# Initial loads in another order, with semaphores of their own, on an eight-core macaron block

### Which function is being tuned?

```python
x = x + 0.5 * ffn(layernorm(x))      # "ffn" is itself a stack of 6 layers, below
x = x + attn(layernorm(x))           # one plain softmax attention, 128 wide
x = x + 0.5 * ffn(layernorm(x))

def ffn(x):                          # x: (4, 512, 128)
    for i in range(6):
        x = attn_layer(shift_tokens(x)) + x   # 16 heads of 64, window 32, rotary q and k,
                                              # q and k normalised and scaled, softmax(8 q k), @ V @ Wo
        x = ffn_layer(shift_tokens(x)) + x    # layer norm, W1, a * gelu(gate), W2
    return x

def shift_tokens(t):                 # the second half of the features comes from the token before
    a, s = split(t, 2, -1)
    s = pad(s, one token in front)[:, :-1]
    return concatenate([a, s], -1)
```

### What was edited?

SyncE issues the loads in another order: after X and the selector, the first group's query and key weights, four small constants, the second group's, the first half of the rotary tables' tokens, the masks, the other weights of the first layer, the second half of the rotary tables, and the weights of the plain attention. The masks are staged in the buffer of heads_out instead of in V. consts_in counts the four small constants alone; masks, rotary halves and attention weights have semaphores of their own, and each is waited for where it is first read. The waits for the fills with zeros move to their first readers as well. ScalarE splits one part of the weights, then the input, then the other five parts; VectorE does the low part of the input ahead of the casts.

```diff
-        mask_in = v_flat[:, 0:MASKS, :]
+        mask_in = heads_out[:].rearrange("p i s -> p (i s)").rearrange("p (i s) -> p i s", s=S)[:, 0:MASKS, :]
...
-        STATES, CONSTS, CASTS, CONSTS_SET, CLEARED = 2 * 16, 7 * 16, 5, 4, 3
+        STATES, CONSTS, CASTS, CONSTS_SET, CLEARED = 2 * 16, 4 * 16, 5, 4, 3
...
             for dst, src in ((X[:], x_t), (row_sel[:].rearrange("p q m -> p (q m)"), spread_sel)):
                 sp.dma_start(dst, src).then_inc(state_in, 16)
-            for dst, src in ((vecs[:], vec), (head_sel[:], sel), (identity[:], ident), (mask_in, mask),
-                             (role[:], roles), (attn_w[:].rearrange("p a m -> p (a m)"), a_w)):
+            load_layer(0, 0)
+            for dst, src in ((identity[:], ident), (head_sel[:], sel), (vecs[:], vec), (role[:], roles)):
                 sp.dma_start(dst, src).then_inc(consts_in, 16)
-            sp.dma_start(rotary[:], rot).then_inc(consts_in, 16)
-            for part in (0, 1, V_LOAD, 2, 3, O_LOAD, UP_LOAD, DOWN_LOAD):
+            load_layer(0, 1)
+            sp.dma_start(rotary[:, :, 0:CT], rot[:, :, 0:CT]).then_inc(rot_half_in[0], 16)
+            sp.dma_start(mask_in, mask).then_inc(masks_in, 16)
+            for part in (V_LOAD, 2, 3, O_LOAD, UP_LOAD, DOWN_LOAD):
                 load_layer(0, part)
+            sp.dma_start(rotary[:, :, CT:S], rot[:, :, CT:S]).then_inc(rot_half_in[1], 16)
+            sp.dma_start(attn_w[:].rearrange("p a m -> p (a m)"), a_w).then_inc(attn_w_in, 16)
...
             layer_norm(0)            # TensorE
             pe.wait_ge(consts_in, CONSTS)
-            pe.wait_ge(consts_cast, CASTS)
-            pe.wait_ge(cleared, CLEARED)
             emit(body, 0)
...
             layer_norm(0)            # ScalarE
-            act.wait_ge(consts_in, CONSTS)
-            for part in SPLIT_ORDER:
-                split_high(0, part)
+            split_high(0, SPLIT_ORDER[0])
             act.wait_ge(n_done, 1)
             shift_in(0)
-            act.wait_ge(cleared, CLEARED)
+            for part in SPLIT_ORDER[1:]:
+                split_high(0, part)
+            act.wait_ge(consts_in, CONSTS)
             emit(body, 0)
...
             layer_norm(0)            # VectorE
+            low_input(0)
             dve.wait_ge(consts_in, CONSTS)
             v.tensor_copy(identity16[:], identity[:]).then_inc(consts_cast, 1)
+            dve.wait_ge(masks_in, 16)
             v.tensor_copy(mask16[:], mask_in).then_inc(consts_cast, 1)
...
-            dve.wait_ge(cleared, CLEARED)
             emit(body, 0)
...
             for buf in (khat, band, band_past):    # GpSimd
                 nc.gpsimd.memset(buf[:], 0.0).then_inc(cleared, 1)
-            pool.wait_ge(cleared, CLEARED)
             for part in SPLIT_ORDER:
                 split_low(0, part)
```

More of the change, by code:

```diff
@@ L255, in macaron @@
         wo_in, wff_in = ([sem(f"{w}_in{side}") for side in range(2)] for w in ("wo", "wff"))
-        rot_in = sem("rot_in")
+        rot_in, rot_half_in = sem("rot_in"), [sem(f"rot_half_in{i}") for i in range(2)]
+        masks_in, attn_w_in = sem("masks_in"), sem("attn_w_in")
         past_in = [sem(f"past_in{g}") for g in range(GROUPS)]
@@ L447, in attention @@
                 z = Z[:, 1:1 + S]
+                pe.wait_ge(attn_w_in, 16)
                 mm(psum[:, 0, :], wk_, z, start=True, stop=True).then_inc(a_k, 1)
@@ L541, in mask_scores @@
                 m = w // GROUPS
+                if w < 2:
+                    pe.wait_ge(consts_cast, CASTS)
                 need(pe, shifted, w - 1)
@@ L567, in heads @@
                 m, gw = divmod(w, GROUPS)
+                if w == 0:
+                    pe.wait_ge(cleared, CLEARED)
                 pe.wait_ge(placed, 2 * (w + 1))
@@ L604, in centre @@
                 t, col, before = TOK[m], CORE_COL[m], Z_mid[:, START[m]:START[m] + TOK[m]]
+                if m == 0:
+                    pe.wait_ge(consts_cast, CASTS)
                 pe.wait_ge(z_mid_set, m + 1)
@@ L815, in place_own @@
                 m = w // GROUPS
+                if w == 0:
+                    act.wait_ge(cleared, CLEARED)
                 act.wait_ge(transposed, w + 1)
@@ L1029, in layer_norm, with next_low_input @@
                 v.tensor_tensor(Z[:, 1:1 + S], N_centred, psum[:, 1, :], ALU.mult).then_inc(n_done, 1)
+            def next_low_input(n):
+                if n:
+                    low_input(n)
             def low_input(n):
@@ L1111, in terms @@
                 n = w // GROUPS
+                if n < 2 and w % GROUPS == 0:
+                    dve.wait_ge(rot_half_in[n], 16)
                 at = slice(START[n], START[n] + TOK[n])
@@ L1146, in place_keys @@
                 m, gw = divmod(w, GROUPS)
+                if w == 0:
+                    dve.wait_ge(cleared, CLEARED)
                 dve.wait_ge(k_norm, w + 1)
@@ L1288, in body @@
                 step(finish, n - 1)
-                step(low_input, n + 1)
+                step(next_low_input, n + 1)
                 unit(place_own, u + 1)
             layer_norm(0)
+            low_input(0)
             dve.wait_ge(consts_in, CONSTS)
             v.tensor_copy(identity16[:], identity[:]).then_inc(consts_cast, 1)
+            dve.wait_ge(masks_in, 16)
             v.tensor_copy(mask16[:], mask_in).then_inc(consts_cast, 1)
```

### What does the profiler show before the change?

The page is one execution under the profiler, slowest core; times in us unless marked ns, Lnnn a source line. Parts: engine busy times, 40 slices in busy tenths (PEclk is TensorE's granted clock), DMA queues, the critical chain, the costliest instruction groups (busy, mean ns, idle before and its releaser), DMA issues.

```text
span 1064.3 us, 30572 instructions; the slowest of 8 cores (1054.5 to 1064.3 us)
## 1 busy us (share of the span) xinstructions
PE 946.5 (89%) x11104; PEld 715.8 (67%) x11104; DVE 824.3 (77%) x2053; ACT 843.0 (79%) x1936; POOL 487.3 (46%) x463
## 2 busy tenths in 40 slices
PE   2889999999999999999877679999999999999995
PEld 1667767777777677777654457777767777777674
DVE  2788888888888889888724497787877987878782
ACT  2588898989888989889832368888879888888874
POOL 5454636545545545454500154444534544544330
PEclk9999999999999999999988789999989999999896
DMA  8310130040041022022200040040130220310100
GB/s 244 93 29 3 36 87 2 2 119 4 3 102 20 2 63 61 2 61 62 81 1 1 0 116 7 2 121 2 51 72 2 61 62 2 102 21 2 17 7 8
DMA packets 65475, 46.10 MB, mean 43 GB/s; under 512 B 52016, under 2 KB 53808, under 8 KB 65072
## 3 DMA queue, kind: packets, MB, share of 16 engines
q1 hardware_dynamic: 65328, 44.15, 16.3%
HBM read 37.67 MB, written 0.18 MB: 36 GB/s over the span
## 4 chain that ended last, share of the span: by engine, by line
PE 63%; ACT 11%; issue 11%; DVE 11%; DMA 1%; POOL 1%; SPq 1%; DVEq 0%; ACTq 0%; POOLq 0%
PE psum L559 13%; PE psum L597 6%; PE psum L423 6%; PE psum L584 5%; PE psum L433 5%; PE psum L483 4%; PE psum L639 4%; PE psum L486 4%; PE psum L484 3%; ACT squares L854 3%; PE psum L666 2%; PE psum L517 2%; ACT band L835 2%; DVE q_terms L1115 2%; DMA wqk<-w_qk_dram 1%
## 5 line engine op out<-in xcount | busy, mean ns | idle before, releaser
L1351 POOL TENSOR_TENSOR probs<-probs,inv_sum 128x512 f32<-128x512 f32 (+1 forms) x96 | 89.8, 935 | 331.8 <-DVE inv_sum L1076 331.8
L559 PE MATMUL psum<-khat,q_rotated 128*32 128x256 f32 x2608 | 169.0, 389 | 11.8 <-issue 11.8
L483 PE MATMUL psum<-xs,wqk_split 128*128 128x256 f32 (+2 forms) x384 | 123.8, 322 | 28.2 <-ACT xs L784 21.3
L1359 POOL TENSOR_TENSOR k_rotated<-k_terms 128x512 f32<-128x512 f32 (+2 forms) x96 | 107.0, 1115 | 78.3 <-DVE k_terms L1115 78.3
L1366 POOL TENSOR_TENSOR q_rotated<-q_terms 128x512 f32<-128x512 f32 (+2 forms) x96 | 106.9, 1113 | 69.2 <-DVE q_terms L1115 68.9
L559 PEld LDWEIGHTS psum<-khat,q_rotated 128*32 128x32 f32 x2608 | 82.5, 111 | 71.2 <-issue 30.6
L1115 DVE SCALAR_TENSOR_TENSOR k_terms<-psum,vecs,rotary 128x512 f32<-128x512 f32 (+2 forms) x192 | 118.0, 656 | 4.1 <-ACT squares L854 3.9
L1344 POOL TENSOR_TENSOR probs<-probs,inv_q 128x512 f32<-128x512 f32 (+1 forms) x96 | 89.8, 935 | 66.7 <-DVE probs L1106 66.0
L1115 DVE SCALAR_TENSOR_TENSOR q_terms<-psum,vecs,rotary 128x512 f32<-128x512 f32 (+2 forms) x192 | 117.9, 655 | 0.0
L486 PE MATMUL psum<-xs,wqk_split 128*128 128x256 f32 (+2 forms) x384 | 113.1, 294 | 5.3 <-DVE xs L1037 5.3
L820 ACT ACTIVATE band<-probs_t 32x256 f32<-32x256 f32 (+1 forms) x288 | 109.4, 380 | 9.6 <-DVE probs_t L1085 5.5
(11 more groups left out here) (136 smaller groups left out, 2052.5 us busy)
## 6 DMA issues: line engine op xcount, KB each, us to landing
wqk<-w_qk_dram SPq DMA_DIRECT2D x48, 256.0 KB, 5.9
wv<-w_v_dram SPq DMA_DIRECT2D x12, 512.0 KB, 6.0
wo<-w_o_dram SPq DMA_DIRECT2D x12, 512.0 KB, 4.9
khat<-khat SPq DMA_DIRECT2D x48, 128.0 KB, 3.2
rotary<-rot_dram SPq DMA_DIRECT2D x2, 2048.0 KB, 12.1
w<-w_dram SPq DMA_DIRECT2D x12, 341.0 KB, 5.5
w<-w_dram SPq DMA_DIRECT2D x12, 192.0 KB, 6.0
V<-mask_dram SPq DMA_DIRECT2D x1, 768.0 KB, 6.2
```

The costliest lines, as they stand in the source:

```text
L483: mm(out, high, xs[:, 0, 0:TOK[n]], start=True, stop=False)
L559: last = mm(bank[WIN * q:WIN * (q + 1), j * width:(j + 1) * width], qr[:, ab, WIN * i:WIN * (i + 1)], khat[:, gw, ab, :, WIN * i:WIN * (i ...
```

### How fast was the old version?

| what | before |
|---|---|
| time, median of 3 runs | 1065.83 us (1064.83 to 1066.74) |
| span of the profiled execution (core 4, the slowest) | 1064.3 us |
| spans of the eight cores | 1054.5 us (core 7) to 1064.3 us (core 4) |
| mean granted TensorE clock, core 7 and core 4 | 0.958 and 0.951 of full speed |
| busy: TensorE matmul, ScalarE, VectorE, GpSimd | 89%, 79%, 77%, 46% |
| chain that ended last, by engine | TensorE 63%, ScalarE 11%, VectorE 11%, DMA 1% |
| TensorE's idle time ahead of its first projection matmul | 12.29 us |

### Did it help?

Change in run time: -0.8%.

The changed kernel took 1056.93 us, the median of 4 runs (1056.42 to 1057.75). The kernel before took 1065.83 us; in the runs beside the changed one the ratio of the times is 0.992, 95% interval 0.9906 to 0.9933, which is 7.1 to 10.0 us less. Every time and ratio here is of executions in which neither die ran slow at a lower granted clock. Between the profiled executions the span fell by 9.7 us, from 1064.3 to 1054.6 us, while the work stayed what it was: TensorE was busy for 946.3 us in the profile after and 946.5 us in the one before.

What follows compares the result with a forecast made beforehand. The prediction took loads to bound the start, until 23.03 us for the last group's query and key weights. Key products starting near 20 us instead of 28.75 save 8.8 us: 1065.8 less 8.8 is 1057.0 us, range 1054.0 to 1060.5.

Steps and rivals of the forecast that it cites:

- Where the kernel is bound: Ahead of the first step: loads bind the path until 23.03 us, with the input's split and first projection behind them.
- The gain at the first key products: Ahead of the first step: key products start near 20 us instead of 28.75, so about 8.8 us go.
- the set-up operations and casts: VectorE ahead of the first key products: 3.0 us of work behind the low input, ending at 19.6 us.
- the last weights: Loads ahead of the first step: last group's weights land at 18.5 to 19 us; split and squares follow, 1.2 us.
- The high part of the input: Input's split ahead of the first step: there about 0.9 us after the layer norm, at 14.4 us at the latest.
- The low part: Input's split ahead of the first step: 2.22 us long, done at 16.6 us, where it was at 26.74.
- The rest of the path: Behind the first products: no work added, each step follows the one before, the shift reaches the end nearly whole.
- The feared fall of the granted clock: Whole kernel, strongest way to a slower end: a fall of 0.008 costs 11 us, giving 1068 us; slower 0.03.
- the bytes ahead of the last weights: Loads ahead of the first step: 3.96 MB instead of 5.3 MB issued up to the last group's weights, moved by about 17 us.

### Why was the prediction right?

The forecast was 1057.0 us (1054.0 to 1060.5) for a kernel at 1065.8 us; it took 1056.93 us, a ratio of 0.992 (0.9906 to 0.9933).

The main cause of the outcome: ahead of the first step the engines waited for loads that they didn't yet need, and had put the split of the input behind those waits. Issue order, order of work and separate counts together let the first key products start at 21.2 us instead of 28.75 us. It takes all three. With the old order of work alone put back the kernel took 1061.4 us; with the old order of the loads alone, 1064.5 us; with one count for all constants alone, which makes TensorE and VectorE wait until 28.46 us for the weights of the plain attention, 1067.1 us, no faster than before (ratio 1.0013, 1.0001 to 1.0025). With counts of their own in both cases, the new loads without the new order of work give 0.0042 of the time and the new order of work without the new loads 0.0015, where both together give 0.008.

Point by point:

- Where the kernel is bound. The prediction said that the start waits on loads, up to the last group's weights at 23.03 us, and that the input's split only stood behind them in the lists. Right: the input was split 10.5 us earlier (16.23 instead of 26.74 us), and in the chain of the changed kernel's slowest core this stretch has no loads.
- The gain at the first key products was mis-sized: 8.8 us were forecast (a start near 20 us), 7.5 us came (21.23 us; 7.3 as the median of the cores). Two paths lead to that start, and both were sized too short. On VectorE's, the set-up operations and casts were to take 3.0 us, as they had before, and took 4.9 (16.27 to 21.20 us), as three of them lay beside GpSimd's splits; this path ended last on the slowest core. On ScalarE's, the last weights were to land at 18.5 to 19 us and landed at 19.7, so that by the rows the first squares were ready near 20.9 us.
- Two further terms were off and cancelled. The high part of the input was to be there at 14.4 us and came at 15.35, as the layer norm's last row operation took 1.32 us instead of 0.29 beside GpSimd's first split, and the selector for its sums landed 0.33 us later. The low part was to take 2.22 us and took 0.85, GpSimd being idle for nearly all of it. So the input was split at 16.23 us, where 16.6 was forecast.
- The reason for the long set-up is shown: with GpSimd made to wait, the same operations took 0.29, 0.23, 0.22 and 0.29 us instead of 1.32, 1.19, 1.16 and 1.28. The first key products then started at 20.5 to 20.6 us as the median of the cores instead of 21.4, so this was worth about 0.8 us of the 1.5 that the medians are short of the forecast. The trace of before had the sign of it, two subtractions of one shape side by side, one of 0.22 us and one, started behind GpSimd's split, of 1.25 us; the prediction carried over their sum as if it were a constant. From the timeline before:

```profile
19.99 0.22 DVE L1298 TENSOR_TENSOR centre_w<-identity,mean_w 64x128 f32<-64x128 f32 x1
20.00 2.60 POOL L1331 TENSOR_TENSOR wqk_split<-wqk,wqk_split 128x512 fp32r<-128x512 f32 x2 [10.14 <-ACT wqk_split L794]
20.22 1.25 DVE L1299 TENSOR_TENSOR centre_w<-identity,mean_w 64x128 f32<-64x128 f32 x1
```

- The rest of the path was called neutral, with the shift to reach the end nearly whole. The first step gave 1.2 us more: by the rows, keys and queries were both projected and squared by the time VectorE was through with its casts, and the inverse lengths came 3.54 us behind the start of the key products instead of 4.81. The second step's input started 8.5 us earlier and the first stack's last one 8.6 us earlier, so through the first stack the shift did pass whole. In the second stack it lay between 9.3 and 7.4 us, and the median core ended 7.8 us earlier, the slowest 9.7. The two errors at the start, 1.3 us too much and 1.2 us too little, cancelled, and the time moves by a microsecond between executions (1056.42 to 1057.75): that the time came out at the forecast 1057 to a tenth of a microsecond is luck.
- The feared fall of the granted clock by 0.008, to a time of 1068 us, did not come: core 4 had 0.951 before, and the slowest core of the changed kernel has 0.952. Over all cores the mean was 0.9536 in four executions of the changed kernel, which spread from 0.9514 to 0.9551, and 0.9545 in 22 of the kernel before; so a small loss is neither shown nor ruled out.
- That the bytes ahead of the last weights set their landing is borne out, though not its size. With the rotary tables loaded whole, 1 MB more, the kernel took 1059.1 us, the split of the value weights began 3.0 us later (20.83 instead of 17.78 us, on the slowest cores), and VectorE idled 3.01 us for the work behind the weights. In the changed kernel those weights landed 0.7 us or more later than their bytes were forecast to allow.

### What carries over to other kernels?

An early wait for a joint count waits for its last load, whoever needs that load: split the count before moving a late load behind the others, since with one count left in place the new orders were worth nothing here. Order of issue and order of work are one change: either without the other gave about half of the gain or less. And where set-up operations of VectorE are moved, ask what GpSimd does at that time, and take their durations from rows in which they overlap, or don't, as they will.

### What did the runs show of the hardware?

- Small VectorE operations with operands in on-chip memory took about the length of a GpSimd operation that ran beside them, on the changed kernel's slowest core: 1.16 to 1.32 us instead of 0.22 to 0.29, ending within 0.2 us of the end of GpSimd's split of 1.26 to 1.29 us. A mask cast of 0.95 us took 2.06 beside it. A pair of key products, of which one tensor comes from PSUM, kept 1.41 us whether GpSimd worked beside it (21.01 to 23.58 us in the changed kernel) or not (28.75 us in the kernel before). The Trainium skill says in "SBUF — State Buffer", section "SBUF: two separate sides", that VectorE (in a two-port mode, or with two inputs in that memory against a GpSimd operation that reads it) and GpSimd take a shared pair of ports as an exclusive lock, held for the whole instruction; with that rule the traces agree, for these operations by 1.16 to 1.32 us against 0.22 to 0.29.
- The rotary tables in two halves go as more and smaller packets: 9,702 packets in the first 70 us of the changed kernel, 7,766 with the tables whole, for the same 9.75 MB. From 5.25 to 12.25 us, in slices of 1.75 us, the changed kernel moved 146, 221, 137 and 231 GB/s, the kernel with whole tables 225, 233, 309 and 234, and the kernel before 151, 287, 349 and 312. The late landing of the last weights (19.7 us instead of at most 19) may be the price of the halves; no run measured it by itself, and each of these rows is from one core of one execution.
